# Halving the values' products of a cross attention, and taking two layer norms' inverse roots on GpSimd as a power

## The chip, the cores and the metric

The kernel runs on one core of one Trainium2 chip. The metric is the device time in microseconds of one execution. TensorE is called PE below, its weight loads PEld, VectorE DVE, ScalarE ACT, GpSimd POOL and SyncE SP, as in the profile.

## What is computed

One decoder layer in float32 on x of shape 4 x 512 x 256 (2,048 rows), pre-norm, in three parts:

```python
x = x + _L0_attn_ref(_layernorm(x), w_qkv, w_out)      # 16 heads of 64, causal window of 64
x = x + _L0_xattn_ref(_layernorm(x), ctx, ctx)         # 16 heads of 16, keys = values = ctx, no weights
x = x + _L0_ffn_ref(_layernorm(x), w_router, w1, w3, w2, sw1, sw3, sw2)   # top 2 of 8 experts, and a shared one

def _layernorm(x, eps=1e-05):
    m = mean(x); v = var(x)
    return (x - m) / sqrt(v + eps)

def _L0_xattn_ref(q, k, v):                            # per batch and head, d = 16
    scores = einsum('bqnd,bknd->bnqk', qh, kh) / sqrt(d)
    return einsum('bnqk,bknd->bqnd', softmax(scores), vh)
```

## The kernel before

The five engines each have one program, written out by hand; semaphores tie them together, and the order in which an engine does things is the order of its code. The stages, with the microseconds at which they lie in the profiled execution:

- From the start to 363: the windowed self attention, 32 steps of one pair of heads and one batch (`pair_step`). In the last steps the second layer norm of batches 0 to 2 is slipped in: DVE takes the variances (`stats2`, L883) at the end of steps 3, 6 and 9 of the last twelve, ACT takes their square roots (`ln_scalar`, L285), and DVE takes the reciprocals and scales the rows in the following step (`rows2`, `ln_rows`).
- From 363 to 593: the cross attention, 16 groups numbered n = 4b + g, for batch b and four heads g. All of it is described below.
- From 593 to 607: the logits of the router for the first three batches, then what is left of the last group.
- From 607 on: the shared expert, the routing, the scatter of rows by POOL and 39 tiles of rows through their experts.

A group of the cross attention holds four kinds of work on PE:

- **Maxima's units** (`scores_unit`, `cross_scores`, L1239): eight a group, each two matmuls of 512 columns into two PSUM banks. They score queries against keys, only so that DVE can take each row's maximum (`cross_max`, L864). Units run fourteen ahead of the group that needs them, on banks 0 to 3, so a unit waits for DVE's maximum of the unit two before. The maxima of a group go through a small transpose on PE (`turn_max`, L1250, called "turned maxima"), an ACT copy (`copy_mT`, L700) and two small DMAs into the operands.
- **Exponent's products** (`cross_exp_scores`, L1257): sixteen a group, 512 columns each, keys along partitions. Product u goes into bank 4 or 5, by turns, and ACT takes its exponential (`exponentials`, L742) into `ex`. Product u waits for exponential u-2, since there are two banks. `ex` holds two key tiles (k odd or even) of four heads.
- **Values' products** (`cross_values`, L1264): four a group, one for each key tile k. Each is four float32 matmuls of 512 columns that write 32 partitions each, so the four heads lie side by side in the array, and accumulates into bank 6 over k.
- **The sums' way out**: after the fourth values' product ACT copies bank 6 (`xoT`, L759), PE turns it with four transposes (`turn_sums`, L1402), and DVE divides and adds to the residual (`cross_add`, L924 to L930).

PE's order within a group is a loop over eight positions i (`cross_group` of PE). Positions 0 to 6 hold two exponent's products and one unit; values' products 0 and 1 stand at positions 2 and 4, number 2 at the end of position 6, and number 3 after the first exponent's product of the next group, two products on. The sums are turned at the group's end. When the units have run out (from the second position of group 14 on) a position has only the two exponent's products, and in group 15 the rows of the third layer norm are turned beside them (`rows_beside`).

ACT's square roots need another activation table than its exponentials, and each change of table is an instruction of its own (ACT_TABLE_LOAD). Besides steps 3, 6 and 9 of the self attention there are three later square roots: the second layer norm of batch 3 in group 2 of the cross attention, after its second exponential (`ROOTS_AT` = 1); the third layer norm of batches 0 to 2 at the same place of group 14; and that of batch 3 after group 15. In each case `ln_rows` on DVE waits for the root and takes its reciprocal.

POOL, in the cross attention, splits queries into bf16 parts (`split_queries`) in groups 2 and 3 and copies a batch's values into `vp` (`values`) once the batch before is through; otherwise it waits.

## Time and profile before

| | |
|---|---|
| median of 3 runs | 947.68 us (942.65, 947.68, 948.13) |
| profiled execution | 943.69 us, its span 941.9 us |
| busy: PE, PEld, DVE, ACT, POOL | 95%, 55%, 56%, 45%, 22% of the span |
| granted TensorE clock, mean | 0.987 of 2.4 GHz |

The span runs from the first to the last instruction of the program. Matmuls overlap in the array, and the trace gives each its whole latency, so that "busy" on PE does not mean that it could do nothing more: the distance from start to start is what a matmul costs. "Idle before" in a row is how long the engine had nothing running, and the name behind the arrow is what ended it.

### The profile page before, as it was taken

How to read it: one execution, taken by the hardware profiler on the slowest of the kernel's cores; microseconds unless marked ns; L12 is line 12 of the kernel's file. 1: busy time of each engine (PE TensorE's matmuls, PEld its weight loads, DVE VectorE, ACT ScalarE, POOL GpSimd, SP SyncE). 2: the span in 40 equal slices, each digit the busy share in tenths (PEclk: the TensorE clock that was granted, in tenths of full speed). 3: DMA queues.
4: the chain of work that ended last, by engine and by line, in shares of the span. 5: the costliest groups of instructions: out<-in, count | busy, mean ns of one | idle time of the engine just before them, and what ended most of it. 6: DMA issues, size and time to landing. Idle time of an engine off the chain costs nothing.

```text
span 941.9 us, 16713 instructions
## 1 busy us (share of the span) xinstructions
PE 892.9 (95%) x5790; PEld 520.2 (55%) x5791; DVE 524.9 (56%) x935; ACT 426.0 (45%) x1113; POOL 205.5 (22%) x249
## 2 busy tenths in 40 slices
PE   5999999999999998899999998899999999999997
PEld 3767766776777664232222222556556666666664
DVE  6656676666677896877787795452222222222225
ACT  3755455445555556577777777221122222222210
POOL 2645412211224323020000000017411111111120
PEclk9999999999999999999999999699999999999999
DMA  8921120000003001324324404142411111111107
GB/s 245 226 82 40 52 88 6 17 6 17 7 1 102 18 18 35 93 77 147 88 82 112 112 2 156 38 157 100 90 32 42 44 45 45 45 45 45 45 23 273
DMA packets 71457, 68.17 MB, mean 72 GB/s; under 512 B 15986, under 2 KB 62482, under 8 KB 71410
## 3 DMA queue, kind: packets, MB, share of 16 engines
q1 hardware_dynamic: 68002, 58.20, 21.7%
q0 software_dynamic: 3408, 9.34, 2.8%
q8 instruction: 29, 0.48, 0.2%
q14 instruction: 18, 0.15, 0.1%
HBM read 44.48 MB, written 22.88 MB: 72 GB/s over the span
## 4 chain that ended last, share of the span: by engine, by line
PE 79%; DVE 8%; issue 3%; POOL 3%; ACT 3%; DMA 2%; SPq 1%; DVEq 0%; POOLq 0%; ACTq 0%
PE ps L1561 15%; PE ps L1575 7%; PE ps L1163 6%; PE ps L1264 6%; PE ps L1257 6%; PE ps L1147 6%; PE ps L1154 5%; PE ps L1216 5%; PE ps L1239 5%; PE ps L1204 3%; POOL xsort L638 3%; PE ps L1182 3%; PE ps L1191 3%; DVE xnm L864 2%; PE ps L1499 2%
## 5 line engine op out<-in xcount | busy, mean ns | idle before, releaser
L864 DVE TENSOR_REDUCE xnm<-ps 128x2 f32<-128x1024 f32 x128 | 152.5, 1218 | 38.9 <-PE ps L1239 38.1
L742 ACT ACTIVATE region_b<-ps 128x512 f32<-128x512 f32 x256 | 145.1, 594 | 55.2 <-PE ps L1257 51.1
L1561 PE MATMUL ps<-region_a,xn 128*128 x312 | 143.9, 604 | 0.1
L666 ACT ACTIVATE region_a<-ps,nmax 128x128 f32<-128x128 f32 x256 | 90.4, 366 | 69.4 <-DVE nmax L831 69.2
L566 POOL TENSOR_TENSOR region_a<-region_a,rinv 128x512 f32<-128x512 f32 x64 | 66.5, 1040 | 214.9 <-DVE rinv L837 214.9
L1257 PE MATMUL ps<-region_b 98*128 98x512 bf16 x256 | 91.4, 388 | 15.0 <-ACT region_b L742 12.7
L1081 DVE TENSOR_TENSOR region_b<-region_b,ps 128x512 f32<-128x512 f32 x39 | 26.8, 687 | 137.5 <-ACT region_b L797 137.5
L1561 PEld LDWEIGHTS ps<-region_a,xn 128*128 128x128 f32 x312 | 56.1, 189 | 60.8 <-issue 56.7
L797 ACT ACTIVATE region_b<-ps 128x512 f32<-128x512 f32 x39 | 23.3, 597 | 135.7 <-PE ps L1561 135.7
L644 POOL DMA_INDIRECT ydst<-xn,dest x39 | 37.6, 965 | 207.2 <-ACT xn L803 207.2
L1239 PE MATMUL ps<-region_b 96*128 96x512 bf16 x256 | 76.6, 381 | 5.1 <-DVE xnm L864 4.8
L1575 PE MATMUL ps<-region_b 128*128 x312 | 73.8, 379 | 0.9 <-DVE region_b L1085 0.9
L1257 PEld LDWEIGHTS ps<-region_b 98*128 98x128 bf16 x256 | 22.5, 96 | 93.7 <-ACT region_b L742 77.9
L1575 PEld LDWEIGHTS ps<-region_b 128*128 128x128 f32 x312 | 59.2, 190 | 25.3 <-issue 19.3
L1264 PE MATMUL ps<-region_b 128*32 128x512 f32 x512 | 69.5, 616 | 1.4 <-ACT region_b L742 1.4
L1163 PE MATMUL ps<-region_a,xnT 128*128 128x128 f32 x512 | 64.9, 280 | 0.0
L1147 PE MATMUL ps<-xnT,region_a 128*128 128x512 f32 x128 | 62.3, 610 | 2.1 <-ACT xnT L653 1.2
L1163 PEld LDWEIGHTS ps<-region_a,xnT 128*128 128x128 f32 x512 | 60.1, 192 | 2.9 <-issue 0.5
L1216 PE MATMUL ps<-region_a 128*128 128x256 f32 x256 | 61.1, 381 | 0.2
L1154 PE MATMUL ps<-xnT,region_a 128*128 128x512 f32 x128 | 60.3, 593 | 0.0
L1499 PE MATMUL ps<-xnT,region_b 128*128 128x512 f32 x128 | 58.4, 614 | 0.0
L829 DVE TENSOR_TENSOR ps<-ps,mask 128x512 f32<-128x512 f32 x64 | 44.4, 694 | 16.9 <-PE ps L1182 16.9
(138 smaller groups left out, 1200.6 us busy)
## 6 DMA issues: line engine op xcount, KB each, us to landing
region_a<-in_L_ffn_w_dram SPq DMA_DIRECT2D x16, 512.0 KB, 3.4
region_b<-scr_k SPq DMA_DIRECT2D x96, 64.0 KB, 2.5
xsort<-zrow SPq DMA_DIRECT2D x1, 4992.0 KB, 21.7
xn<-xsort SPq DMA_DIRECT2D x39, 128.0 KB, 2.0
region_b<-in_L_ffn_w_dram SPq DMA_DIRECT2D x8, 512.0 KB, 7.8
region_a<-ydst SPq DMA_DIRECT2D x8, 512.0 KB, 7.6
region_a<-in_L_attn_w_qkv_dram SPq DMA_DIRECT2D x16, 192.0 KB, 2.9
scr_k<-region_a SPq DMA_DIRECT2D x24, 128.0 KB
```

Source lines behind the costliest of these rows:

```text
L666: nc.scalar.activation(pr[:, b % 2, h, t, :], ps[:, SCORES + h, t * P:(t + 1) * P], ACT.Exp, bias=nmax[:, b % 2, j:j + 1], accum_out=rsum[ ...
L742: nc.scalar.activation(ex[:, k % 2, h, :], ps[:, 4 + u % 2, :], ACT.Exp).then_inc(ex_ready, 1)
L864: nc.vector.tensor_reduce(xnm[:, par, h, 2 * q2:2 * q2 + 2], ps[:, bank:bank + 2, :], AXX, ALU.max, negate=True).then_inc(nmax_ready, 1)
L1147: mm = nc.tensor.matmul(ps[:, QB, :], w[:, c, 0, :], xnT[:, c, b * S:(b + 1) * S], start=(c == 0), stop=(c == DC - 1))
L1154: mm = nc.tensor.matmul(ps[:, KB, :], w[:, c, 1, :], xnT[:, c, b * S:(b + 1) * S], start=(c == 0), stop=(c == DC - 1))
L1163: mm = nc.tensor.matmul(ps[:, VB, t * P:(t + 1) * P], xnT[:, c, k0:k0 + P], w[:, c, 2, :], start=(c == 0), stop=(c == DC - 1))
L1216: mm = nc.tensor.matmul(ps[:, banks[i], j * D:(j + 1) * D], oT[:, t * P:(t + 1) * P], w[:, :], start=True, stop=True)
L1239: mm = nc.tensor.matmul(ps[:, bank + j, :], qp[0:XS, hh, (2 * q2 + j) * P:(2 * q2 + j + 1) * P], kp[0:XS, hh, :], start=True, stop=True)
L1257: mm = nc.tensor.matmul(ps[:, 4 + u % 2, :], kp[0:XS + 2, HG * g + h, k * P:(k + 1) * P], qp[0:XS + 2, HG * g + h, :], start=True, stop=True)
L1264: mm = nc.tensor.matmul(ps[32 * h:32 * h + 32, 6, :], vp[:, k, HG * g + h, :], ex[:, k % 2, h, :], start=(k == 0), stop=(k == QT - 1), ski ...
L1561: mm = nc.tensor.matmul(ps[:, bank, :], xgT[:, par, c, :], we[:, c, :], start=(c == 0), stop=(c == DC - 1))
L1575: mm = nc.tensor.matmul(ps[:, 6 + par, 0:D], hidT[:, par, m, :], we[:, m, :], start=(m == 0), stop=(m == FC - 1))
```

## The change

There are three edits.

1. A values' product is cut in two by queries: each half is the same four matmuls with 256 columns in place of 512. There are eight halves a group, one at the end of every position, one position behind the place where its exponentials are complete; the eighth falls to position 0 of the next group. `pv_done` so counts to 8 a group. Within a position the order is now the same everywhere: exponent's product, unit, exponent's product, half.
2. The sums of a group are therefore copied by ACT after exponential 3 of the next group, turned by PE at position 4 of the next group, and added by DVE after the maximum of that group's fifth unit. In the last batch the last two additions stand on both sides of what the routing needs.
3. ACT's square root and DVE's reciprocal stay for the first layer norm only. For the second and third, POOL raises the variance to the power -1/2, in the same small tile, with a tensor_tensor of an operand filled with -0.5.

The core of the diff:

```diff
         def ln_rows(dve, n, t0, t1, k):
-            dve.wait_ge(std_ready, k)
-            nc.vector.reciprocal(rstd[:, t0:t1], std[:, t0:t1]).then_inc(rstd_ready, 1)
+            if n == 0:
+                dve.wait_ge(std_ready, k)
+                nc.vector.reciprocal(rstd[:, t0:t1], std[:, t0:t1]).then_inc(rstd_ready, 1)
             dve.wait_ge(rstd_ready, k)
...
+            def inverse_roots(t0, t1, k):
+                pool.wait_ge(var_ready, k)
+                nc.gpsimd.tensor_tensor(rstd[:, t0:t1], rstd[:, t0:t1], minus_half[:, t0:t1], ALU.pow).then_inc(rstd_ready, 1)
...
                 normalise(LAST + k, k)
+                if k in (3, 6, 9):
+                    b = k // 3 - 1
+                    inverse_roots(QT * b, QT * (b + 1), B + b + 1)
...
+            inverse_roots(NT - QT, NT, 2 * B)
             for m in range(3 * DC, B * DC):
                 split_queries(m)
...
+            inverse_roots(0, NT - QT, 2 * B + 1)
+            inverse_roots(NT - QT, NT, 2 * B + 2)
...
-            cross_group(2, True, {1: [lambda: ln_scalar(act, NT - QT, NT, 2 * B)], 15: [lambda: copy_xqT(3 * DC, 7)]})
+            cross_group(2, True, {15: [lambda: copy_xqT(3 * DC, 7)]})
...
-            def cross_values(n, g, k):
+            def cross_values(n, b, g, k, half):
+                if g == 0 and half == 0:
+                    pe.wait_ge(vp_ready, QT * b + k + 1)
                 pe.wait_ge(ex_ready, 16 * n + 4 * k + 4)
+                if k == half == 0 and (not isinstance(n, int) or n > 0):
+                    pe.wait_ge(xoT_ready, n)
+                qs = slice(half * S // 2, (half + 1) * S // 2)
                 for h in range(HG):
-                    mm = nc.tensor.matmul(ps[32 * h:32 * h + 32, 6, :], vp[:, k, HG * g + h, :], ex[:, k % 2, h, :],
-                                          start=(k == 0), stop=(k == QT - 1), skip_group_check=True)
+                    mm = nc.tensor.matmul(ps[32 * h:32 * h + 32, 6, qs], vp[:, k, HG * g + h, :], ex[:, k % 2, h, qs],
+                                          start=(k == half == 0), stop=(k == QT - 1), skip_group_check=True)
                 mm.then_inc(pv_done, 1)
...
+            def cross_group(n, b, g, units, more, beside=None, ahead=0):
                 for i in range(8):
                     if i < 7:
                         cross_exp_scores(n, g, 2 * i + 2)
+                    elif more:
+                        pe.wait_ge(m_loaded, 32 * (n + 2))
+                        cross_exp_scores(n + 1, (g + 1) % NG, 0)
+                    if i < units:
+                        scores_unit(n, b, g, AHEAD + i)
+                    if i < 7:
                         cross_exp_scores(n, g, 2 * i + 3)
+                    elif more:
+                        cross_exp_scores(n + 1, (g + 1) % NG, 1)
                     if beside:
                         beside(i)
+                    values_at(n, b, g, i)
+                    if i == 3 and more:
+                        turn_max(n + 1, (g + 1) % 2, left=0 if units == 8 else n - 1)
+                    if i == 4:
+                        pe.wait_ge(xoT_ready, n)
+                        turn_sums(n - 1)
...
             def queries_behind(i):
                 if i == 6:
-                    pe.wait_ge(m2T_ready, 4)
+                    pe.wait_ge(x2_ready, 2)
                     turn_queries(3 * DC, 7)
```

How PE's program moves, shown for group 2. L1257 (after: L1287) is an exponent's product, L1239 (L1269) a unit, L1264 (L1301) a values' product with its four matmuls of 32 partitions, and L1250 (L1280) and L1402 (L1439) are the turned maxima and the turned sums. Before, from the group's third unit on:

```order
L1239 MATMUL ps<-region_b 128x512 x2
L1257 MATMUL ps<-region_b 128x512
L1264 MATMUL ps<-region_b 32x512 x4
L1257 MATMUL ps<-region_b 128x512 x2
L1239 MATMUL ps<-region_b 128x512 x2
L1250 MATMUL ps<-ident_b,xm2 8x128 x4
L1257 MATMUL ps<-region_b 128x512
L1239 MATMUL ps<-region_b 128x512 x2
L1257 MATMUL ps<-region_b 128x512
L1264 MATMUL ps<-region_b 32x512 x4
```

After, positions 2 to 4 of a group:

```order
L1287 MATMUL ps<-region_b 128x512
L1301 MATMUL ps<-region_b 32x256 x4
L1287 MATMUL ps<-region_b 128x512
L1269 MATMUL ps<-region_b 128x512 x2
L1287 MATMUL ps<-region_b 128x512
L1301 MATMUL ps<-region_b 32x256 x4
L1280 MATMUL ps<-ident_b,xm2 8x128 x4
L1287 MATMUL ps<-region_b 128x512
L1269 MATMUL ps<-region_b 128x512 x2
L1287 MATMUL ps<-region_b 128x512
L1301 MATMUL ps<-region_b 32x256 x4
L1439 MATMUL ps<-ident,region_b 128x128 x4
```

The whole products have become halves with one unit and two exponent's products between each two of them, and the turned sums (those of the group before) stand right behind a half in the middle of the group.

ACT's program around the square root of group 2, before (L742 is an exponential, L759 the copy of the sums, L287 the square root, L700 the copy of the maxima):

```order
L759 ACTIVATE region_b<-ps 128x512
L742 ACTIVATE region_b<-ps 128x512
L287 ACT_TABLE_LOAD
L287 ACTIVATE std<-rstd 128x4
L742 ACT_TABLE_LOAD
L742 ACTIVATE region_b<-ps 128x512 x8
L700 ACTIVATE xmT<-ps 8x512
```

and after (L760, L764 and L719 are the exponential and the two copies):

```order
L760 ACTIVATE region_b<-ps 128x512 x10
L764 ACTIVATE region_b<-ps 128x512
L760 ACTIVATE region_b<-ps 128x512 x6
L719 ACTIVATE xmT<-ps 8x512
```

The square root and both table loads are gone, and the sums' copy stands between exponentials of the next group.

## Rows read from the trace of the kernel before

**Rows 1.** Windows: stretch, length, busy us of each engine, PEclk, DMA share, GB/s

```profile
363.00:413.70 50.70, 44.15 (x268) 14.97 (x267) 37.26 (x55) 34.59 (x60) 4.88 (x7) 1.00 0.26 73
413.70:537.30 123.60, 118.03 (x654) 36.11 (x653) 96.72 (x118) 90.93 (x163) 9.27 (x17) 1.00 0.36 102
537.30:565.10 27.80, 25.99 (x145) 7.69 (x144) 26.38 (x52) 20.09 (x36) 0.91 (x3) 1.00 0.11 33
```

**Rows 2.** Timeline of PE, the turned sums: start, us, engine, line, operation, count

```profile
397.59 0.66 PE L1402 MATMUL ps<-ident,region_b 128*128 128x128 f32 x4
...
413.69 0.55 PE L1402 MATMUL ps<-ident,region_b 128*128 128x128 f32 x3
...
455.28 0.66 PE L1402 MATMUL ps<-ident,region_b 128*128 128x128 f32 x4
...
468.92 0.66 PE L1402 MATMUL ps<-ident,region_b 128*128 128x128 f32 x4
...
581.18 0.66 PE L1402 MATMUL ps<-ident,region_b 128*128 128x128 f32 x4 [0.40 <-ACT region_b L759]
```

**Rows 3.** Timeline of PE within the steady group from 455.28 on

```profile
457.27 0.39 PE L1257 MATMUL ps<-region_b 98*128 98x512 bf16 x1 [0.47 <-ACT region_b L742]
...
458.15 0.59 PE L1239 MATMUL ps<-region_b 96*128 96x512 bf16 x2
458.59 0.38 PE L1257 MATMUL ps<-region_b 98*128 98x512 bf16 x1
458.90 1.06 PE L1264 MATMUL ps<-region_b 128*32 128x512 f32 x8
459.89 0.60 PE L1257 MATMUL ps<-region_b 98*128 98x512 bf16 x2
```

**Rows 4.** Chain of waits, float32 records of 512 and 256 columns in runs of eight

```profile
681.73 3.45 PE ps L1561 x8
...
691.10 1.73 PE ps L1575 x8
```

**Rows 5.** Timeline of PE, around the two square roots in the cross attention

```profile
401.75 0.39 PE L1257 MATMUL ps<-region_b 98*128 98x512 bf16 x1 [2.63 <-ACT region_b L742]
...
565.12 0.66 PE L1402 MATMUL ps<-ident,region_b 128*128 128x128 f32 x4
565.62 0.60 PE L1239 MATMUL ps<-region_b 96*128 96x512 bf16 x2
566.05 0.59 PE L1257 MATMUL ps<-region_b 98*128 98x512 bf16 x2
569.28 0.39 PE L1257 MATMUL ps<-region_b 98*128 98x512 bf16 x1 [2.64 <-ACT region_b L742]
```

**Rows 6.** Timeline of ACT at the square root of group 14

```profile
565.81 1.28 ACT L287 ACT_TABLE_LOAD   x1
567.11 0.21 ACT L287 ACTIVATE std<-rstd 128x12 f32<-128x12 f32 x1
567.34 1.28 ACT L742 ACT_TABLE_LOAD   x1
```

**Rows 7.** Windows, two microseconds of group 14 behind that wait

```profile
572.00:574.00 2.00, 2.00 (x11) 0.59 (x8) 2.00 (x7) 1.08 (x2) 0.00 (x0) 0.50 0.00 0
```

**Rows 8.** Timeline of PE: the first logits, and the turned rows of batch 3

```profile
593.34 8.86 PE L1473 MATMUL ps<-wr,xnT 128*128 128x8 f32 x48 [0.88 <-DVE xnT L971]
...
616.50 0.71 PE L292 MATMUL ps<-ident,xn 128*128 128x128 f32 x5
```

**Rows 9.** Timeline of DVE: variances and reciprocals of step 7, and the last reciprocal

```profile
308.19 0.17 DVE L271 TENSOR_SCALAR rstd<-mv 128x4 f32<-128x4 f32 x1
...
312.72 0.17 DVE L279 RECIPROCAL rstd<-std 128x4 f32<-128x4 f32 x1
...
610.94 0.18 DVE L279 RECIPROCAL rstd<-std 128x4 f32<-128x4 f32 x1 [0.27 <-ACT std L287]
```

**Rows 10.** The page, part 5: POOL's only costly float32 operation of two inputs

```profile
L566 POOL TENSOR_TENSOR region_a<-region_a,rinv 128x512 f32<-128x512 f32 x64 | 66.5, 1040 | 214.9 <-DVE rinv L837 214.9
```

More of the change, by code:

```diff
@@ L48 @@
 EPS = 1e-5
-ROOTS_AT, EXP_AT = 1, 15
+EXP_AT = 15
 AHEAD = 14
@@ L550, in _, with values @@
                                     pattern=[[1, P]], channel_multiplier=-1).then_inc(route_consts_ready, 1)
-            def values(b):
+            def values(b, t0=0, t1=QT):
                 src = cs[:, bass.ds(b * QT, QT), :].rearrange("p t (h d) -> p t h d", h=H)
-                for t in range(QT):
+                for t in range(t0, t1):
                     nc.gpsimd.tensor_copy(vp[:, t, :, 0:XD], src[:, t]).then_inc(vp_ready, 1)
@@ L612, in _ @@
             with pool.Fori(1, B) as b:
-                pool.wait_ge(pv_done, NG * QT * b)
-                values(b)
+                for t in range(QT):
+                    pool.wait_ge(pv_done, 2 * (QT * (NG * b - 1) + t + 1))
+                    values(b, t, t + 1)
+            inverse_roots(0, NT - QT, 2 * B + 1)
+            inverse_roots(NT - QT, NT, 2 * B + 2)
             def write_dest(i, t0, t1):
@@ L740, in exponentials, with copy_sums @@
                 if k >= 2:
-                    act.wait_ge(pv_done, 4 * n + k - 1)
+                    act.wait_ge(pv_done, 2 * (4 * n + k - 1))
+                elif not isinstance(n, int) or n > 0:
+                    act.wait_ge(pv_done, 2 * (4 * n + k - 1))
                 nc.scalar.activation(ex[:, k % 2, h, :], ps[:, 4 + u % 2, :], ACT.Exp).then_inc(ex_ready, 1)
+            def copy_sums(n):
+                act.wait_ge(pv_done, 8 * (n + 1))
+                nc.scalar.activation(xoT[:, :], ps[:, 6, :], ACT.Copy).then_inc(xoT_ready, 1)
             exponentials(0, 0)
+            exponentials(0, 1)
             def cross_group(n, more, at={}, own_max=True):
-                for u in range(1, 16):
+                for u in range(2, 16):
                     exponentials(n, u)
+                    if u == 3 and (not isinstance(n, int) or n > 0):
+                        copy_sums(n - 1)
                     for then in at.get(u, ()):
@@ L941, in cross_group, with add_prior @@
                         then()
-                cross_add(n, b, g)
+                    if i == min(4, units - 1):
+                        add_prior(n, b, g)
+            def add_prior(n, b, g):
+                if g:
+                    cross_add(n - 1, b, g - 1)
+                else:
+                    cross_add(n - 1, b - 1, NG - 1)
             def first_group():
@@ L1014, in _ @@
                 copy_xn3T(m)
+            cross_add(B * NG - 2, B - 1, NG - 2)
             choose(0, 0, NT - QT)
[L1016 removed]
+            cross_add(B * NG - 1, B - 1, NG - 1)
             dve.wait_ge(x2_ready, B * NG)
@@ L1434, in cross_group @@
-                if more:
-                    cross_exp_scores(n + 1, (g + 1) % NG, 1)
-                pe.wait_ge(xoT_ready, n + 1)
-                pe.wait_ge(m2T_ready, n + 2 if more else n + 1)
-                if units < 8:
-                    pe.wait_ge(x2_ready, n)
-                if behind:
-                    pe.wait_ge(xqT_ready, behind)
-                turn_sums(n)
+                    values_at(n, b, g, i)
+                    if i == 3 and more:
+                        if ahead:
+                            pe.wait_ge(xqT_ready, ahead)
+                        turn_max(n + 1, (g + 1) % 2, left=0 if units == 8 else n - 1)
@@ L1446, in queries_behind @@
+                    if i == 4:
+                        pe.wait_ge(xoT_ready, n)
+                        if more:
+                            pe.wait_ge(m2T_ready, n + 2)
+                        if units < 8:
+                            pe.wait_ge(x2_ready, n - 1)
+                        turn_sums(n - 1)
             def queries_behind(i):
                 if i == 6:
-                    pe.wait_ge(m2T_ready, 4)
+                    pe.wait_ge(x2_ready, 2)
                     turn_queries(3 * DC, 7)
@@ L1452, in queries_ahead @@
                 if i == 2:
-                    pe.wait_ge(x2_ready, 3)
+                    pe.wait_ge(xqT_ready, 3 * DC + 1)
                     turn_queries(3 * DC + 1, 7)
@@ L1457, in _ @@
             cross_group(1, 0, 1, 8, True)
-            cross_group(2, 0, 2, 8, True, queries_behind, behind=3 * DC + 1)
+            cross_group(2, 0, 2, 8, True, queries_behind)
             cross_group(3, 0, 3, 8, True, queries_ahead, ahead=3 * DC + 2)
```

71 lines of the change are left out of this document (24 added, 47 removed).

## Prediction

> **What bounds the kernel now.** I read the windows by stage first, then the timeline of one steady group, engine by engine, and the waits in it.
>
> PE works 95% of the span, so what counts is whether PE does less, or waits less. The change touches the cross attention above all, from 363 to 593 us. In its steady part, 413.7 to 537.3, nine groups take 123.6 us [rows 1], and one, from 455.28 to 468.92, takes 13.64 us [rows 2].
>
> Priced by distance from start to start, that group holds on PE: 32 matmuls of exponent's products and units at 0.22 us (458.15 to 458.59 for two) = 7.0; four values' products, each of which moves the next exponent's product from 458.59 + 0.22 to 459.89, so 1.08 each [rows 3] = 4.3; the turned sums 0.50 (565.12 to 565.62 [rows 5]) and the turned maxima 0.3 (estimate, from the sums: four transposes too, narrower). Sum 12.1 us. The other 1.5 us of the 13.64 are waits, in five or six pieces like the 0.47 us at 457.27, for ACT's exponentials [rows 3]. DVE is busy 96.72 and ACT 90.93 of 123.6 us [rows 1]: neither is full. What ends last is the handing to and fro of two banks. While PE sits a microsecond in a values' product ACT runs out of scores, and PE then waits for ACT. PE, at 12.1 of 13.64, is close behind as a bound of its own.
>
> **Halves in steady groups.** 512 float32 columns take 3.45/8 = 0.43 us a record and 256 take 1.73/8 = 0.216 [rows 4], and a values' product has two such passes with its four heads side by side. From its start to the next product are 0.99 us [rows 3], of which the columns are 0.87 and 0.12 is fixed. A half so takes 2 x 0.216 + 0.12 = 0.56. Ahead of it stand 0.31 us in place of 0.22 (458.59 to 458.90 [rows 3]), paid each time too. A half then adds 0.65 to PE, eight add 5.2, where four whole ones added 4.3. PE's demand becomes 7.0 + 5.2 + 0.8 = 13.0 us. No trace shows a half. Its bounds are 0.50 (half of 0.99) and 0.99 (nothing saved); I take 0.56, since both of its parts have rows.
>
> Do waits remain? One position is now 4 x 0.22 + 0.09 + 0.56 = 1.53 us. An exponent's product takes 0.39 until its end [rows 3], the exponential 0.6, the two handings some 0.05 each: the product two further on can start 1.1 us after it, and it now starts 1.53 after it. DVE needs 1.22 us for a unit. Both fit, and the slack of 0.4 takes up the copies of sums and maxima on ACT. So I take 13.1 us a group. Over nine groups: 9 x 13.1 = 117.9, plus 0.7 for the turned queries of group 3 and loop ends, 118.6 against 123.6: **-5.0 us**.
>
> In groups 12 and 13 the moments of the third norm come on top on DVE, busy 26.38 of 27.8 us [rows 1]. Faster PE soon waits for DVE there: **-0.7**, not -1.1.
>
> **The square roots on ACT.** In group 14 ACT has a table load of 1.28, a root of 0.21 and another load of 1.28 [rows 6], and PE then waits 2.64 us where a common wait is 0.47: 2.2 us lost. Group 2 shows the same, 2.63 [rows 5]. The third, in groups' terms, is after group 15, where its load runs while ACT is idle, and the reciprocal waits only 0.27 [rows 9]. Those of steps 3, 6 and 9 lie beside DVE's own work. What goes there is DVE's reciprocal, 0.17 and the gap behind it, at 312.72 [rows 9], three times: **-0.4**.
>
> *ScalarE: Activation LUTs* of the Trainium skill, section "What ACT_TABLE_LOAD costs", gives a load of 1,283 ns plus a drain of 1,380 ns for each change of table. By it a root with two changes would cost 5.3 us, and the two roots on the path 6 us more than I count. The trace shows the loads and no drain: 565.81 + 1.28 = 567.09, and the root starts at 567.11 [rows 6].
>
> **Group 2.** Its 16.1 us (397.59 to 413.69 [rows 2]) become 13.1 + 0.5 for the turned queries. But these now wait for the addition of group 1's sums (`queries_behind`, x2_ready), which DVE makes only after the maximum of the fifth unit (1.2) and its own 1.2 us; PE comes to position 6 about a microsecond before that. So 14.6: **-1.5**. Behind this wait on PE stand the half and all of position 7; ACT runs dry for as long.
>
> **Groups 14 and 15.** From 565.62 to the logits at 593.34 [rows 5, 8] are 27.7 us. Of these 2.2 are the root. After that stall the granted clock falls to 0.50 (1.2 GHz, the lower of two levels), and PE, with 2.00 us busy of 2.00, runs at half pace for these two microseconds [rows 7] and parts of both their neighbours; worth 1 us and more, and I take 1.5. Without the stall I expect no fall. With hardly any units a position is two exponent's products and a half: 0.22 + 0.31 + 0.56 = 1.09 on PE, and about 1.23 with two exponentials of 0.6 in line. Group 14: 1.53 + 7 x 1.23 + 0.35 (second unit) + 0.8 = 11.3. Group 15: 1.23 + six positions with four transposes more (1.09 + 0.5) and 0.5 for sums = 11.3, and 0.7 of waits for turned rows: 23.3 against 27.7, **-4.4**.
>
> **Groups 0 and 1** (363 to 397.59) have DVE behind with its maxima and PE waiting for it: **-0.5**, between +1 and -2.
>
> **POOL's power.** No row shows one. The nearest is the tensor_tensor of 512 columns at 1,040 ns [rows 10]; here are 4 or 12 columns. Bounds: nothing, and 2 ns a column times whatever a power needs. I take 0.5 us. It is hidden: after step 6 the variances are there at 308.4 and the rows are scaled from 312.9 on, so a power of up to 4 us delays nobody; at the end DVE's rows of batch 3 would be late by its whole time, but PE turns these rows only at 616.50, over 3 us after they are written [rows 8, 9]. If the cover were gone, each would cost its own length.
>
> *GPSIMD Engine Reference* of the skill, section 2.1, states about 6 us for the first call of a freshly loaded kernel on POOL. If the power were one, step 3's rows would come about 2 us late, once. In this trace nothing is seen of that kind for the operations POOL uses.
>
> **Sum.** -5.0 - 0.7 - 0.4 - 1.5 - 4.4 - 0.5 = -12.5. After 593 the two last halves stand side by side behind the logits (+0.1), and what follows hangs on the last sums: the gain reaches the end. From the profiled execution's 943.69 that gives 931.2. The runs of before lie at 942.65, 947.68 and 948.13 and the profiled one near the lower of them; their mean with it is 945.5, which gives 933.0. I predict **933 us**.
>
> **Rivals.**
> 1. *The half is dearer than its columns.* PE is the bound after the change, so the price of a half goes straight into all groups. At 0.56 + 0.07 = 0.63 a steady group is where it was (eight times 0.07 is the 0.55 saved); the time is then about 940, since roots and the clock stay gained. For: two passes into narrow tiles are never seen shorter here. Against: 0.87 of 0.99 are columns. Chance 0.26.
>    *TensorEngine Tiling*, Key Properties, of the skill says that a change of tiling mode drains PE. There are twice as many such changes. The trace agrees so far: the next full product starts 0.12 us behind the columns.
> 2. *Slower.* The same place with a half at 0.80: PE's position is 1.77, a group 15.0, over 11 groups +15, with -7 of the rest 953. It is over 1% slower from 0.85 on. For: nothing but the upper bound 0.99. Chance 0.05.
> 3. *PE waits anew* at joints that the change makes: the sums' copy behind exponential 3, the first half waiting for it, the addition in group 2. At 0.3 us a group over 16 groups the gain is 12.5 - 5 = 7.5: 938. For: the copy takes ACT 0.6 us between two exponentials. Against: slack 0.4 a position. Chance 0.14.
> 4. *More than that*: groups 0 and 1 lose their waits and groups 14 and 15 run at PE's 1.09: 927. Chance 0.15.
>
> My own case holds 0.40. The range over these, without the slow one and the worst of the first, is 926 to 943. About 1% is what a measurement of this kernel can tell from no change. Below 938.2 is faster: my case, the fourth, and half of the third: 0.62. Within 1%: 0.33. Slower: 0.05.
>
> **What would show it.** Steady groups of 13.0 to 13.2 us between turned sums; halves with 0.56 us to the next product; almost no wait of PE for exponentials in them; no table load between 363 and 603, no fall of the clock near 571; group 2 near 14.6 with a wait of the turned queries for DVE; 23 us from group 14's start to the logits; powers under 4 us. A half of 0.63 or more, or a clock that falls elsewhere, would make the number wrong.

## The result, and the profile after

| | before | after |
|---|---|---|
| median, beside each other | 946.88 us (4 runs, 942.65 to 948.13) | 932.99 us (4 runs, 927.41 to 936.58) |
| ratio | | 0.9849, 95% interval 0.9811 to 0.9888 |
| profiled execution | 943.69 us, span 941.9 | 934.39 us, span 932.6 |

The changed kernel is 1.5% faster; 933.0 was predicted. The two profiled executions are 9.3 us apart, not 12.5. The windows below are cut at the same places in both: the first exponent's product of groups 0, 1, 2, 3, 12, 14 and 15, the first logits, and the end. Columns as in [rows 1]. After:

```profile
364.18:379.59 15.41, 14.48 (x127) 6.80 (x127) 7.58 (x10) 9.99 (x18) 3.34 (x4) 1.00 0.12 39
379.59:395.66 16.07, 14.40 (x110) 4.62 (x108) 15.42 (x25) 10.19 (x18) 1.01 (x1) 1.00 0.28 74
395.66:410.38 14.72, 13.68 (x113) 4.97 (x109) 13.59 (x20) 10.91 (x20) 0.00 (x0) 1.00 0.40 110
410.38:531.83 121.45, 119.31 (x945) 41.15 (x941) 96.67 (x116) 92.29 (x164) 10.95 (x18) 0.99 0.38 103
531.83:558.88 27.05, 26.23 (x213) 8.96 (x209) 25.57 (x50) 20.69 (x37) 1.81 (x3) 1.00 0.18 51
558.88:570.76 11.88, 11.37 (x98) 3.81 (x95) 10.89 (x25) 9.82 (x19) 1.26 (x1) 1.00 0.08 26
570.76:583.36 12.60, 12.23 (x113) 5.90 (x109) 4.30 (x7) 8.82 (x17) 0.00 (x0) 1.00 0.76 271
583.36:932.60 349.24, 336.16 (x1210) 206.33 (x1210) 98.41 (x224) 67.75 (x140) 70.90 (x78) 0.97 0.23 72
```

The kernel before, cut alike; four of the eight:

```profile
395.49:411.60 16.11, 13.40 (x81) 4.37 (x77) 12.48 (x19) 12.82 (x21) 0.00 (x0) 1.00 0.32 87
411.60:535.18 123.58, 118.01 (x654) 36.01 (x652) 96.71 (x117) 91.41 (x164) 9.90 (x16) 1.00 0.36 103
...
563.02:579.08 16.06, 12.68 (x66) 3.24 (x63) 10.30 (x23) 12.71 (x21) 0.00 (x0) 0.89 0.08 28
579.08:593.34 14.26, 12.25 (x81) 5.16 (x77) 5.26 (x9) 8.99 (x16) 0.00 (x0) 1.00 0.64 229
```

The other four take 15.33, 16.79, 27.84 and 348.56 us, and cross attention starts at 363.37.

| stretch | forecast | the two profiles |
|---|---|---|
| up to cross attention | -0.4 | +0.8 |
| groups 0 and 1 | -0.5 | -0.6 |
| group 2 | -1.5 | -1.4 |
| groups 3 to 11 | -5.0 | -2.1 |
| groups 12 and 13 | -0.7 | -0.8 |
| groups 14 and 15 to the logits | -4.4 | -5.8 |
| behind | +0.1 | +0.7 |
| sum | -12.4 | -9.2 |

The prediction's own sum of -12.5 leaves out the +0.1 of the last row. Three terms are right within 0.1 us, and two small ones miss by 1.2 and 0.6. The large one is missed by 2.9 us. The timeline of PE shows where; these are turned sums as in [rows 2]:

```profile
433.30 0.55 PE L1439 MATMUL ps<-ident,region_b 128*128 128x128 f32 x3
450.10 0.55 PE L1439 MATMUL ps<-ident,region_b 128*128 128x128 f32 x3
463.13 0.44 PE L1439 MATMUL ps<-ident,region_b 128*128 128x128 f32 x2
...
541.29 0.44 PE L1439 MATMUL ps<-ident,region_b 128*128 128x128 f32 x2
```

From 450.10 on a group takes 13.03 us (463.13 to 541.29 is six of them), where 13.1 was forecast and 13.64 stood before [rows 2]. One interval, 433.30 to 450.10, takes 16.8. The halves in a steady group, PE's timeline:

```profile
455.87 0.38 PE L1287 MATMUL ps<-region_b 98*128 98x512 bf16 x1
456.18 0.64 PE L1301 MATMUL ps<-region_b 128*32 128x256 f32 x8
456.75 0.39 PE L1287 MATMUL ps<-region_b 98*128 98x512 bf16 x1
...
457.73 0.64 PE L1301 MATMUL ps<-region_b 128*32 128x256 f32 x8
```

A half moves the next product 456.75 - 456.18 = 0.57 us on (0.56 forecast), and stands 0.31 behind the one ahead of it, as [rows 3] had it for a whole one. A position is 457.73 - 456.18 = 1.55 us, no wait in it. The long interval:

```profile
436.30 0.64 PE L1301 MATMUL ps<-region_b 128*32 128x256 f32 x8
439.07 0.58 PE L1287 MATMUL ps<-region_b 98*128 98x512 bf16 x1 [2.13 <-DMA region_b<-xmT]
```

PE waits 2.13 us for group 5's maxima. The chain of waits, followed back over this stretch, shows what made them late (start, us, what):

```profile
427.50 0.43 SPq L439
...
427.98 0.69 SPq L369
...
430.76 0.62 SPq L369
...
431.43 4.81 DMA scr_q<-region_a
...
436.51 0.65 SPq L435
...
437.22 1.73 DMA region_b<-xmT
```

The chain lies in SP's queue: behind group 3's keys a load of weights (L439), the six stores of later queries' halves (L369, `store_parts` behind `load_behind(0)`, 427.98 to 431.38), their landing, which SP waits for, and only then the load of the maxima (L435). From the end of group 3's last exponent's product, for which SP waits before it loads the keys, to the landing of the maxima nothing in this chain waits for PE. Right behind the wait the granted clock is at its lower level, 1.2 GHz, with PE busy throughout (a window):

```profile
439.10:442.50 3.40, 3.40 (x14) 0.95 (x15) 1.23 (x1) 1.19 (x2) 0.00 (x0) 0.50 0.82 194
```

Half speed for 3.4 us costs 1.7. Wait and clock together: the two intervals from 423.84 to 453.67 take 15.23 + 14.60 us, where 2 x 13.03 would be due, 3.8 more. With them the term would have been -5.9.

The power is POOL's one new operation. Its tile's view, and the rows of the last batch behind it:

```profile
L574 POOL TENSOR_TENSOR rstd<-rstd,minus_half x6: 1006/1009/2268, 276.3 to 600.0; 128x4 f32<-128x4 f32 x5, 128x12 f32<-128x12 f32 x1
...
  DVE xn L285: 1.1, 1
```

Five with 4 columns take 1.01 us each, the one with 12 takes 2.27 (minimum, median and maximum are 1006, 1009 and 2268 ns). Once, at the very last, DVE waits 1.1 us for it.

### The profile page after: what moved, and what is told of

Its sections match the earlier page's. It is cut to its first block, busy times and chain, and to the rows that moved or that the text cites. A ratio compares the mean times of both kernels' runs of the same rounds, so it can differ in the third digit from the quotient of the medians.

```text
span 932.6 us, 17862 instructions
## 1 busy us (share of the span) xinstructions
PE 894.4 (96%) x6302; PEld 529.7 (57%) x6303; DVE 525.8 (56%) x929; ACT 413.3 (44%) x1096; POOL 213.4 (23%) x256
## 4 chain that ended last, share of the span: by engine, by line
PE 81%; DVE 8%; issue 3%; POOL 3%; DMA 2%; ACT 1%; SPq 1%; POOLq 0%; ACTq 0%; DVEq 0%
PE ps L1590 15%; PE ps L1604 7%; PE ps L1301 6%; PE ps L1287 6%; PE ps L1193 6%; PE ps L1177 6%; PE ps L1184 5%; PE ps L1246 5%; PE ps L1269 5%; PE ps L1234 3%; POOL xsort L657 3%; PE ps L1212 3%; PE ps L1221 3%; PE ps L1528 2%; DVE xnm L886 2%
## 5 line engine op out<-in xcount | busy, mean ns | idle before, releaser
L760 ACT ACTIVATE region_b<-ps 128x512 f32<-128x512 f32 x256 | 146.8, 594 | 51.3 <-PE ps L1287 48.0
L1287 PE MATMUL ps<-region_b 98*128 98x512 bf16 x256 | 96.7, 387 | 3.6 <-DMA region_b<-xmT 2.1
L1301 PE MATMUL ps<-region_b 128*32 128x256 f32 x1024 | 82.9, 397 | 1.4 <-ACT region_b L760 1.4
L819 ACT ACTIVATE region_b<-ps 128x512 f32<-128x512 f32 x39 | 23.3, 597 | 135.9 <-PE ps L1590 135.9
L1269 PE MATMUL ps<-region_b 96*128 96x512 bf16 x256 | 77.0, 382 | 5.0 <-DVE xnm L886 5.0
L1287 PEld LDWEIGHTS ps<-region_b 98*128 98x128 bf16 x256 | 24.2, 96 | 61.0 <-issue 24.7
```

Source lines behind the costliest of these rows:

```text
L760: nc.scalar.activation(ex[:, k % 2, h, :], ps[:, 4 + u % 2, :], ACT.Exp).then_inc(ex_ready, 1)
L1269: mm = nc.tensor.matmul(ps[:, bank + j, :], qp[0:XS, hh, (2 * q2 + j) * P:(2 * q2 + j + 1) * P], kp[0:XS, hh, :], start=True, stop=True)
L1287: mm = nc.tensor.matmul(ps[:, 4 + u % 2, :], kp[0:XS + 2, HG * g + h, k * P:(k + 1) * P], qp[0:XS + 2, HG * g + h, :], start=True, stop=True)
L1301: mm = nc.tensor.matmul(ps[32 * h:32 * h + 32, 6, qs], vp[:, k, HG * g + h, :], ex[:, k % 2, h, qs], start=(k == half == 0), stop=(k == QT ...
```

## The experiments

All are compared with the kernel before, run beside them. The mean granted clock is that of all executions of a kernel in the batch; "at full clock" is the mean over them of time x clock, a reckoning of mine that takes out what the clock takes (it treats all of the time as PE's). In the three batches the kernel before had medians 947.17, 948.91 and 948.46, clocks 0.984, 0.984 and 0.985, and 932.2, 932.5 and 934.9 us at full clock.

| kernel | median us | ratio, interval | clock | at full clock |
|---|---|---|---|---|
| changed kernel, first runs | 932.99 | 0.9849 (0.9811 to 0.9888) | 0.989 | 922.0 |
| roots only | 940.96 | 0.9933 (0.9904 to 0.9962) | 0.989 | 930.5 |
| halves and order only | 938.54 | 0.9912 (0.9884 to 0.9939) | 0.985 | 925.0 |
| stores earlier | 929.24 | 0.9806 (0.9772 to 0.9839) | 0.990 | 919.7 |
| whole products, new order | 938.27 | 0.9881 (0.9836 to 0.9926) | 0.987 | 924.5 |
| stores and addition earlier | 928.56 | 0.9802 (0.9753 to 0.9851) | 0.988 | 918.5 |
| before, stores earlier | 947.71 | 0.9977 (0.9941 to 1.0014) | 0.986 | 932.2 |
| changed kernel again | 936.07 | 0.9857 (0.9826 to 0.9889) | 0.986 | 923.1 |
| stores and addition earlier, again | 930.77 | 0.9804 (0.9773 to 0.9835) | 0.990 | 921.0 |
| roots only, stores earlier | 940.73 | 0.9915 (0.9884 to 0.9945) | 0.989 | 930.6 |

The first batch after the first runs holds roots only, halves and order only, stores earlier and whole products; the second holds "stores and addition earlier" and "before, stores earlier"; the third the last three rows. Two kernels ran once only: quarters, 935.32 us at a clock of 0.985 (921.3 at full clock), and four powers, 933.11 us at 0.987 (921.0). Of these two only the stages are read.

### The two parts of the change apart

**Roots only**: the kernel before, with the third part of the diff alone.

```
+            def inverse_roots(t0, t1, k):
+                pool.wait_ge(var_ready, k)
+                nc.gpsimd.tensor_tensor(rstd[:, t0:t1], rstd[:, t0:t1], minus_half[:, t0:t1], ALU.pow)...
-            cross_group(2, True, {1: [lambda: ln_scalar(act, NT - QT, NT, 2 * B)], 15: ...
+            cross_group(2, True, {15: ...
```

> The kernel before with one part of the change: GpSimd's power takes the inverse roots of the second and third norm, nothing else moves. My theory: the two stalls of about 2.6 us behind ScalarE's table loads (401.75 and 569.28 in the trace of before) shrink to common waits of about 0.5 us, 2 x 2.2 us less, and the granted clock does not fall to 0.50 at 571 (1.5 us): 6 us less than before, a ratio of 0.994, and group 14 near 13.7 us in place of 16.1. The steady groups stay at 13.6. Rival: the stalls are only the place where PE waits for something else that is also late (DVE's chain of maxima in group 2), so half or more of them comes back as other waits: 2 us less or nothing, 0.998 to 1.000.

The ratio is 0.9933, the 6 us expected, but the way to it is not the one that I had: at full clock it is 1.6 us (932.2 to 930.5), so the other 4.6 are the clock's (0.984 to 0.989), of which this profile shows a part. The windows of groups 3, 4 and 14:

```profile
410.40:424.44 14.04, 13.40 (x78) 4.27 (x76) 10.93 (x14) 11.03 (x20) 7.07 (x8) 1.00 0.34 91
424.44:439.32 14.88, 13.05 (x76) 3.98 (x73) 10.72 (x13) 10.05 (x18) 1.43 (x4) 1.00 0.50 143
562.93:575.79 12.86, 11.39 (x67) 3.11 (x63) 9.98 (x22) 9.94 (x18) 1.26 (x1) 1.00 0.10 30
```

Group 14 goes from 16.06 to 12.86 us: 3.2, of which the clock (0.89 before, 1.00 here) is 1.7. The stall itself was so worth 1.5, not 2.2. Group 2 goes from 16.11 to 14.01. In its profile of before the clock did not fall there; behind the same root in the kernel "before, stores earlier" it did, from 402.7 to 409.5, so other executions can gain more than this one shows. But group 4, with the same work as before, goes from 13.89 up to 14.88, by a wait of 1.28 us for the same maxima:

```profile
439.32 0.39 PE L1266 MATMUL ps<-region_b 98*128 98x512 bf16 x1 [1.28 <-DMA region_b<-xmT]
```

So a quicker group 2 alone already runs into SP's chain, with no halves in the kernel, and pays back 1.0 of the 2.1 us there.

**Halves and order only**: the changed kernel with ACT's roots and DVE's reciprocals back.

```
-            inverse_roots(NT - QT, NT, 2 * B)                      # POOL, and the other three places
+            ln_scalar(act, NT - QT, NT, 2 * B)                     # ACT: group 2 after exponential 1
+                if g == NG - 2:
+                    ln_scalar(act, 0, NT - QT, 2 * B + 1)          # ACT: group 14 after exponential 1
```

> The changed kernel with ScalarE's square roots and VectorE's reciprocals put back where they stood; halves and the new order stay. My theory: two stalls of 2.2 us come back in groups 2 and 14, with them a fall of the clock: 5 to 6 us more than the changed kernel, a ratio to before of 0.990 to 0.993. Steady groups stay 13.03 us. Rival: the new order, with PE 0.6 us ahead a group, cannot hide a root's two loads as well as the old one (exponentials 0 and 1 of the next group stand behind them): 3 us or more a stall, ratio 0.995 or above.

Ratio 0.9912, inside what was expected. Group 2 takes 18.68 us against 14.72 in the changed kernel, group 14 takes 14.80 against 11.88. Each has a fall of the clock for 3.4 us in it (1.7 us), so the roots themselves cost 2.3 and 1.2. The waits on PE:

```profile
401.01 0.39 PE L1286 MATMUL ps<-region_b 98*128 98x512 bf16 x1 [2.00 <-ACT region_b L754]
...
567.73 0.39 PE L1286 MATMUL ps<-region_b 98*128 98x512 bf16 x1 [1.46 <-ACT region_b L754]
```

Both are shorter than the 2.63 and 2.64 of before [rows 5], and neither group pays 3 us for its root, so the rival falls. By the groups' lengths the root costs 2.3 and 1.2 in the new order and 2.1 and 1.5 in the old one (roots only): much the same. Ratios multiply to 0.9933 x 0.9912 = 0.9846, beside the changed kernel's 0.9849. With intervals of 0.003 to either side this says only that no large gain is counted twice.

### What the halving gives, and what the order

**Whole products, new order**: the values' product of a position pair stands whole where its second half stood.

```
+                if half == 0:
+                    return
-                qs = slice(half * S // 2, (half + 1) * S // 2)
-                    mm = nc.tensor.matmul(ps[32 * h:32 * h + 32, 6, qs], vp[...], ex[:, k % 2, h, qs],
+                    mm = nc.tensor.matmul(ps[32 * h:32 * h + 32, 6, :], vp[...], ex[:, k % 2, h, :],
```

> The changed kernel with the values' products whole again, 512 columns at the place of each second half, in the new order of exponent's products and units. It parts the halving from the reordering. My theory: the halves themselves give the gain, since a block of 1.0 us on PE leaves ScalarE without scores: a steady group stays at 13.5 to 13.7 us and the time is 5 us or more above the changed kernel, ratio to before near 0.991. Rival: the order gives it (a unit between the two exponent's products of each position, values behind both), and whole products cost PE less in all (7.0 + 4.3 + 0.8 = 12.1 us): a group of 12.4 to 12.9, as fast as the changed kernel or faster, ratio 0.985 or below.

Both theories are off. Six steady groups take 79.49 us, 13.25 each, where the halves take 13.03 and the old order 13.64. PE's timeline in one of them:

```profile
469.66 1.06 PE L1302 MATMUL ps<-region_b 128*32 128x512 f32 x8
...
471.93 0.39 PE L1287 MATMUL ps<-region_b 98*128 98x512 bf16 x1 [0.23 <-ACT region_b L760]
```

ACT does run dry behind a whole product, as I held; but a product of scores that was put between hides much of it, and a wait of 0.1 to 0.3 us is left in three places of a group (the longest, the one shown, stands behind ACT's copy of the sums). These are windows of six groups each: before, whole products in the new order, and halves (from the kernel with stores earlier, below):

```profile
455.28:537.28 82.00, 78.48 (x433) 23.79 (x432) 64.39 (x79) 60.30 (x108) 1.93 (x6) 1.00 0.34 97
463.91:543.40 79.49, 76.66 (x436) 23.47 (x433) 65.00 (x82) 59.45 (x108) 3.20 (x8) 1.00 0.37 100
458.40:536.56 78.16, 78.16 (x628) 26.89 (x625) 65.62 (x82) 61.16 (x109) 3.21 (x8) 1.00 0.38 102
```

With halves PE is busy all of the time. The order is worth 0.39 us a group, nearly two thirds of the 0.61, and the halving on top of it 0.22 (it adds to PE's work and takes away the last waits). Halves in the old order were not run, so how much they would give without the order stays open. The two theories shared a mistake: each gave all to one cause. The distance of the medians is not the halving's worth: the profiled execution of this kernel has a fall of the clock in group 1 (381.8 to 388.6, at 0.50) that the changed kernel's first profile has not.

**Quarters**: the size of a piece alone, on top of the kernel with earlier stores (below).

```
-                qs = slice(half * S // 2, (half + 1) * S // 2)
-                for h in range(HG):
+                for part in (2 * half, 2 * half + 1):
+                    qs = slice(part * S // 4, (part + 1) * S // 4)
+                    for h in range(HG):
```

> The kernel with the stores moved ahead, each half of a values' product cut once more: two pieces of 128 columns in a row at the place of the half of 256. It changes the size of a piece alone. My theory, as in the prediction: the fixed 0.12 us behind the columns and the 0.09 ahead are paid where the tiling changes, once a position, and not for each piece. Two quarters then cost 4 x 0.108 + 0.12 + 0.09 = 0.65 us like the half, and a steady group stays within 0.2 us of 13.03. Rival: the price is one of each piece, 0.1 to 0.2 us, so a position grows from 1.54 to 1.65 or 1.75 and a steady group to 13.9 or 14.6 us.

The two quarters, in PE's timeline:

```profile
490.83 0.64 PE L1303 MATMUL ps<-region_b 128*32 128x128 f32 x16
491.40 0.39 PE L1288 MATMUL ps<-region_b 98*128 98x512 bf16 x1
```

They move the next product 0.57 us on, as the half did. Turned sums at 489.37 and 502.44: a group of 13.06 to 13.07 against 13.03. Twice as many pieces cost 0.03 us a group, so the 0.12 us behind the columns and the 0.09 ahead are paid once a position, where the kind of matmul changes, and not for each piece. Both the tiling and the type (bf16 to float32) change there. The 0.12 stands behind the quarters also where the turned sums follow, float32 like them (488.80 to 489.37, 0.57 us), so there the type is not its cause. For the 0.09 tiling and type are not parted. *TensorEngine Tiling*, Key Properties, of the Trainium skill has it that a change of tiling mode drains PE; by this rule quarters side by side are free, and the run agrees.

### The chain of SP

**Stores earlier**: the changed kernel, with the six stores ahead of the loads of group 3's queries, keys and weights.

```
                     load_max(n + 1, (g + 1) % NG)
+                    if isinstance(b, int) and g == NG - 1:
+                        store_parts(scr_q, parts_ready, B * DC, range(3 * DC, B * DC))
                     sp.wait_ge(st_filled, 16 * (n + 1))
...
             load_behind(0)
-            store_parts(scr_q, parts_ready, B * DC, range(3 * DC, B * DC))
             wait_stored(2 * B * DC)
```

> The changed kernel with one move on SP: the six stores of the later queries' halves are issued ahead of the loads of group 3's queries, keys and third-layer weights, not behind them; the waits stay. My theory: what holds PE for 2.1 us at 437 in the changed kernel is that SP's queue (key loads, weight loads, six stores at 0.76 us each, their landing of 4.8 us, then the loads of the next maxima) does not follow a group that takes 13.0 in place of 13.7. With the stores some 5 us earlier that wait goes, and the fall of the clock to 0.50 behind it (439.1 to 442.5) too: 3.8 us less than the changed kernel, about 929 us and a ratio to before near 0.981; turned sums from 433.3 to 450.1 (16.8 us) become 13.1 + some tenths. Rival: the landing is slow because the keys' and weights' loads share the DMA engines, or the maxima's load is late of itself: the stores land no sooner in effect, the wait stays over 1 us, and the time is within 1 us of the changed kernel's.

929.24 us, as expected. The move puts the stores also ahead of SP's wait for group 3's last exponent's product. SP's own timeline: the stores, the loads, then the maxima for group 5.

```profile
419.75 4.15 SPq L369 DMA_DIRECT2D scr_q<-region_a  x6
...
425.39 2.77 SPq L390 DMA_DIRECT2D region_b<-scr_k  x6
428.20 0.44 SPq L439 DMA_DIRECT2D region_a<-in_L_ffn_w_dram  x1
431.61 1.45 SPq L435 DMA_DIRECT2D region_b<-xmT  x2
```

The load of the maxima now starts at 431.61, in place of 436.51, and PE's group 4 is a plain one, with PE busy in all of it:

```profile
435.92:448.94 13.02, 13.02 (x108) 4.47 (x105) 10.86 (x14) 10.18 (x19) 0.00 (x0) 1.00 0.38 103
```

All groups from 4 to 11 take 13.02 or 13.03. The rival falls in so far as nothing holds the maxima any longer. What sets the time of the landing stays open: over the six profiles that have the stores in the old place it lies between 3.90 us (before) and 4.81 (the changed kernel's first profile), so up to 0.9 of the 2.13 us is that and not the faster groups.

**Before, stores earlier**: the same move in the kernel before.

> The kernel before with the same move of the six stores on SP alone. My theory: there the chain of loads and stores had come 0.3 us late for group 5 (a wait of 0.295 us for the maxima's load at 439.5), since a group took 13.6 to 14.0 us; so the move gains 0.3 us or nothing, a ratio of 0.999 to 1.000, and its clock stays as it was. It shows that the price of 3.8 us in the changed kernel came up with the faster groups. Rival: the stores' place costs by itself, by contention with the loads: 2 us or more gained here too.

Ratio 0.9977 with an interval that holds 1; at full clock 932.2 against 932.5. Group 4 goes from 13.89 to 13.53 us. So the late stores cost the kernel before 0.36 us, and the changed kernel 1.9 to 2.1 in the wait alone (two profiles): most of the price came with the speed.

**Roots only, stores earlier**: that move on the first kernel.

> The kernel before with the power on GpSimd and the stores moved ahead. In the kernel with the roots alone, group 4 to 5 took 14.88 us in place of 13.89: half of the 2.1 us gained in group 2 was paid back as a wait of 1.28 us for the same load of the maxima. My theory: with the move the interval is 13.5 to 13.6 and the kernel 1.0 to 1.3 us faster than with the roots alone, ratio near 0.992. Rival: something else in that stretch is late too, and it stays at 14.5 or more.

Group 4 goes from 14.88 to 13.53, as forecast: 1.35 us. The whole time doesn't show it: 0.9915 against 0.9933 is within the intervals, and at full clock both stand at 930.5 or 930.6, in batches whose kernels before differ by 2.7. So the gain of 1.35 us is shown by the stage alone.

### The new wait in group 2

**Stores and addition earlier**: on top of the move, in group 2 alone.

```
-            cross_group(2, 0, 2, at={3: [lambda: rows2(3)]})
+            cross_group(2, 0, 2, at={3: [lambda: rows2(3)]}, add_at=3)
...
-                    if i == min(4, units - 1):
+                    if i == min(add_at, units - 1):
```

> The kernel with the stores moved ahead, and in group 2 alone VectorE adds group 1's sums behind its fourth unit's maximum in place of its fifth. My theory: the turned queries' wait of 1.04 us for that addition (<-DVE xs at 408.27 in the kernel with the stores moved) goes, VectorE's next maximum 1.1 us later is hidden: group 2 goes from 14.7 to 13.7 us, the whole 1 us below that kernel, about 928 us, a ratio to before near 0.980. Rival: the maximum is now late in place of the addition, so PE waits about as long for a bank of scores: group 2 stays at 14.5 or more and nothing is gained.

In the changed kernel the turned queries wait as the prediction said:

```profile
409.22 0.66 PE L295 MATMUL ps<-ident,xn 128*128 128x128 f32 x4 [1.04 <-DVE xs L952]
```

With the addition a unit earlier they don't:

```profile
406.94 0.38 PE L1288 MATMUL ps<-region_b 98*128 98x512 bf16 x1
407.23 0.66 PE L295 MATMUL ps<-ident,xn 128*128 128x128 f32 x4
```

and group 2 takes 13.59 us in place of 14.72. That is 1.13 us; the medians of the two kernels (0.9802 and 0.9806) can't tell it; at full clock it is 1.2, from two batches.

**The changed kernel and this one side by side.**

> The changed kernel once more, beside the one with both moves, since their intervals against before overlap. Expected: 932 to 933 us, ratio 0.984 to 0.986, a wait of PE of about 2.1 us (<-DMA region_b<-xmT) between groups 4 and 5.

> The changed kernel with both moves (the six stores ahead on SP, the addition one unit earlier on VectorE in group 2). If the reading of the traces holds, it is 2.1 us (the wait) and 1.1 us (group 2) faster than the changed kernel, and up to 1.7 us more where no fall of the clock follows the wait: 3 to 5 us. Rival: the falls of the clock come as often in other places and swallow it: under 1.5 us.

936.07 and 930.77 us: 5.3 us apart, 0.6%, with disjoint ranges of the single runs (933.35 to 937.76 and 928.13 to 932.74), though the intervals against before still touch. So both moves together are shown; what the addition gives by itself is shown by group 2 alone. The changed kernel was 3 us slower than expected in this batch, at a ratio as forecast. Its profile has the same wait and the same fall of the clock behind it:

```profile
442.70 0.39 PE L1287 MATMUL ps<-region_b 98*128 98x512 bf16 x1 [1.94 <-DMA region_b<-xmT]
```

The kernel with both moves is the fastest here, 2.0% below before.

### The cover of the power

**Four powers**: three more of four columns on a spare tile ahead of each, on the kernel with earlier stores; they compute nothing that is used.

```
                 pool.wait_ge(var_ready, k)
+                for _ in range(3):
+                    nc.gpsimd.tensor_tensor(spare[:], spare[:], minus_half[:, 0:QT], ALU.pow)...
                 nc.gpsimd.tensor_tensor(rstd[:, t0:t1], rstd[:, t0:t1], minus_half[:, t0:t1], ALU.pow)...
```

> The kernel with the stores moved ahead, and on GpSimd three more powers of four columns on a spare tile ahead of each real one, each waited for; they compute nothing that is used. A real one takes 1.01 us, so each pair of variances waits 4.0 us (5.3 at the one of twelve columns). My theory, from the prediction (hidden up to 4 us): nothing is late before the last batch's rows in the tail by more than some tenths, the time is within 1.5 us of the same kernel without them, 926 to 929. Rival: the rows of steps 3, 6 and 9 or group 2's turned queries come late: PE waits 1 us or more at 409 (group 2 over 15.5 us), or the sums of the pair steps move the start of cross attention by 1 us or more for each of three.

933.11 us in a single run, which is above what I wrote: the profile has 0.50 clock in group 1, which alone makes group 1 17.58 us in place of 16.06. The stages tell more than the time. Groups 2 to 14 take the same as without them, within 0.02 us each. At the end PE waits, for the first time:

```profile
601.98 1.09 PE L296 MATMUL ps<-ident,xn 128*128 128x128 f32 x8 [1.27 <-DVE xn L286]
604.02 0.72 PE L1507 MATMUL ps<-wr,xnT 128*128 128x8 f32 x5 [0.94 <-DVE xnT L1009]
```

The second wait is in the changed kernel too; the first is new. So 4 us a power is hidden in group 2, and 5.4 us in groups 13 and 14. At the three steps it is not wholly so: from step 3's variances to the start of cross attention are 88.95 us (274.83 to 363.78), and 88.22 without the three (275.01 to 363.23), 0.7 us more for 9 us of powers. At the last batch 3.2 us more cost 1.3: its cover beyond the real power is 1.9 us. With its real power the last batch so has a cover of about 2.9 us. The theory holds but for these places: 4 us delay hardly anybody.

## Why the prediction was right, and where it was not

**The sum.** 933.0 was right to the tenth, by luck: the base of 945.5 was 1.4 us under the median of before and the change of 12.5 us 1.4 short of the medians' 13.9, and the two cancel. Traced, the change is 9.3 us at equal clocks (0.987 in both profiled executions). The medians hold the clock as well: before has a mean of 0.984 in the later batches (single executions from 0.980 to 0.993), the changed kernel 0.989 in the first runs but only 0.986 when it ran again. Side by side and at full clock the change is worth 11.8 us (934.9 to 923.1).

**Halves in steady groups: the price right, the term missed by 2.9 us.** The half at 0.57, a group at 13.03, and waits gone: all as worked out. One reading was loose: of the waits for exponentials only one in a group is like the 0.47 us at 457.27. The profile names 5.2 us of them in eleven groups, and what is left of the 1.5 us are gaps of 0.1 to 0.2 between starts. The sum of 1.5 was right. The step that failed is "So I take 13.1 us a group. Over nine groups": it carried a figure read in the middle of the stretch over its two first groups, whose limit is another engine's. PE, ACT and DVE had been asked what ends last, SP's queue had not. The trace of before would have shown it. Its chain of waits over the same stretch:

```profile
432.14 0.62 SPq L366
...
432.80 3.90 DMA scr_q<-region_a
...
436.98 0.66 SPq L432
...
437.69 1.72 DMA region_b<-xmT
```

and its end on PE:

```profile
439.54 0.39 PE L1257 MATMUL ps<-region_b 98*128 98x512 bf16 x1 [0.29 <-DMA region_b<-xmT]
```

There the maxima came almost in time, 0.29 us late. The chain starts when group 3's last exponent's product is done, and has to end before group 5's first; it doesn't shorten when PE does (its landing was even 0.9 us longer in the changed kernel), and a group 4 of 13.9 us just covered it. The move of the stores, in three kernels, shows that their place is the cause of the wait. The fall of the clock behind it was named ("a clock that falls elsewhere") and not priced.

**Why the gain per group is there.** The prediction gave it to the end of the waits for exponentials, which holds. It didn't part order from halving; the run does: 0.39 and 0.22.

**Square roots.** 2.2 us a stall and 1.5 for the clock: 2.1 in group 2, where the profile has no fall of the clock, and 3.2 in group 14 for both, in the run with nothing else changed. The 5.3 us for a root that *ScalarE: Activation LUTs*, "What ACT_TABLE_LOAD costs", of the Trainium skill gives are not seen: with the roots put back ACT needs 2.81 us from the first load to the next exponential (564.26 to 567.07). The reciprocals, put at -0.4, gave nothing: from step 3's variances to the start of cross attention are 88.23 us after (275.95 to 364.18) and 88.21 before (275.16 to 363.37). Whatever the reciprocals gave there, the power's own 1.01 us has taken back. The 0.8 us arose ahead of all this, and the start of cross attention lies between 363.2 and 368.4 in all profiles, with no order among the kernels.

**Group 2.** The new wait was forecast by place, cause and size (about 1 us; 1.04), and the group (14.6; 14.72).

**Groups 14 and 15.** -4.4 against -5.8, but the two are cut at different places. Counted as the forecast counts, from behind group 14's second exponent's product, the 27.7 us became 22.94 (560.42 to 583.36), where it had 23.3: group 14 takes 11.45 (11.3), group 15 takes 11.49 (12.0). That is -4.8. The other 1.1 us lie ahead of it, from the group's first exponent's product on: 2.60 before, with the last values' product and the turned sums in it, and 1.54 after. Root and clock, 3.7 of the forecast, were 3.2 (roots only); what is left is the order and the halves, which no run parts here.

**The power** cost 1.01 and 2.27 us, not 0.5, and it didn't matter, as the cover of about 4 us held nearly everywhere (2.9 us at the last batch). Of the 6 us that *GPSIMD Engine Reference*, section 2.1, of the Trainium skill states for the first call of a freshly loaded kernel nothing is seen, neither in a power (1.01 us) nor as a gap: the first starts at 276.26, and its variances were written from 275.94 to 276.11.

**The rivals.** The dearer half and the slower kernel are refuted by 0.57 us and by the quarters. The third (PE waits anew at a joint) came true in kind, at the joint named and at one in SP's queue that was not. Of the fourth, groups 0 and 1 kept their waits for DVE; in group 15 a position with turned rows takes 1.55 us (574.77 to 576.32), which is PE's own pace.

## What to carry to other kernels

When a stage gets faster, ask of every queue that runs beside it, the DMA queues above all, how long its own chain is and what interval covers it now. A small wait in the trace of before (0.3 us here) can be the place where the gain is paid back, as it was here, and a move of stores ahead of loads that nobody is short of freed it. Read the per-group time over every group, not one, before it is multiplied. And when an edit changes both an order and a size, expect both to share the gain, and run each alone.

## What the runs showed of the hardware that I had not expected

- In the cross attention the clock falls to 0.50 for 3.4 or 6.8 us behind some stalls and not behind others of the same kind. Behind the wait for the maxima it falls in both profiles of the changed kernel (2.13 and 1.94 us) and with the roots put back (1.67), but not in roots only (1.28) nor in whole products (1.38). Group 1, with waits of 0.8 and 0.5 us in every kernel of the new order, has a fall in four of the nine profiles of such kernels. Of the three profiles with the square roots on ACT all have one behind the root of group 14, and only two behind that of group 2, with a stall of 2.0 to 2.6 us in each. What decides isn't shown.
- Time x clock of the single executions of a kernel lies within 1 to 4.5 us, where the times lie within 3 to 13 (earlier stores: 919.2 to 920.1 against 926.07 to 930.37; before, in that batch: 930.9 to 933.7 against 939.84 to 951.25). Most of the spread between executions is the clock's.
- POOL's power costs by column: (2268 - 1009) / 8 = 157 ns for each further one and, if that is a straight line, 0.38 us beside them. The tensor_tensor of 512 columns that I had as the nearest row takes 2 ns a column.
- A float32 piece of 128 columns by four heads side by side is no dearer by the column than one of 256: 0.57 us to the next product for two against 0.57 for one.
